# Row sums of three chunks taken by ScalarE, twelve more blocks split, column sums counted later: a nine-product graph kernel on one Trainium2 core

## The chip, the core and the metric

The kernel runs on one core of a Trainium2 chip. The metric is the device time of one execution in microseconds; the profile is one execution taken by the hardware profiler, and its span runs from the first to the last instruction. Five engines work side by side and meet by semaphores: TensorE (PE in the rows, PEld for its weight loads), VectorE (DVE), ScalarE (ACT), GpSimd (POOL, idle here) and SyncE (SP), which issues the loads.

## What is computed

`adj` is a 4096 x 4096 matrix A of float32, `x` is 4096 x 128. Four graph layers follow each other, each with a residual and a layer norm:

```python
# L0: A' = alpha*A + (1-alpha)*I;  relu((A'/rowsum(A')) @ x @ W.T + b)
# L1: x @ W_self + (A @ x / clip(rowsum(A), 1)) @ W_neigh
# L2: three rounds: v = mlp_uv(A @ u); u = mlp_vu(A @ v)     (leaky relu, biases)
# L3: (A/rowsum(A)) @ X @ W_in + (A.T/colsum(A)) @ X @ W_out
x = _layernorm(x + L0(x, adj)); x = _layernorm(x + L1(x, adj))
x = _layernorm(x + L2(x, adj)); x = _layernorm(x + L3(x, adj))
```

In all there are nine products with A or its transpose (products 0 to 8: one in L0, one in L1, five in L2, two in L3), and the sums of A's rows and columns.

## The kernel before

**Blocks.** A product's output, kept transposed as 128 features x 4096 nodes, is cut into 8 chunks of 512 nodes ("rows" 0 to 7 of a product). Each chunk sums over 8 blocks g of A, each 512 x 512, 1 MB, landing as a tile of 128 x 2048 (four quarters of 512). One load of a block is a "visit" v; `VISITS` lists them in the order of loading. A block that serves two neighbouring products is loaded once ("shared"): TensorE then takes a main "turn" for product p and later a second turn ("part", L1001 to L1003 on `ps_part`) for product p+1, whose sum is copied out by ScalarE (L758, `partial`).

**Two ways to multiply.** A *whole* block (L1007, `whole_product`) is four float32 matmuls, two records each in the profile. A *split* block (L1001 to L1003) first becomes two parts of the type fp32r: ScalarE copies it into a second buffer (`hi`, L683, or L679 in four quarters with a running sum), DVE writes the rest over the raw block (`lo`, L991), and TensorE makes three products per quarter, 12 per block. It holds two buffers of 1 MB until its last turn. Whole blocks occur in product 0 alone, those with g >= row (36 of 64).

**Sums of A.** Row sums come from product 0: DVE adds the 8 blocks of a row (L786, L791, into `acc`), folds the result (L810, L812), TensorE sums over the partitions with a column of ones ("deg", L1029), and DVE makes the inverse degree ("degree", L852 to L863). `acc` and `fold` lie on the last two of the 13 buffers, which therefore open for loads only when the last "deg" is done (`wait_free`). Column sums come with the copies of ScalarE: the copy of a block of products 0 (g < row) and 1 (g >= row) runs in four quarters with an accumulator (L679).

**Order.** Nothing is decided at run time. A class `Plan` runs a small model of three engines and the loads with hand-set costs (in ticks), and writes out the order in which PE, ACT and DVE take their work, and the buffer of every load; the engines then follow those lists and wait on semaphores. SP issues the loads in one queue, in the order of the visits, each after `wait_free` of its buffer; at most `AHEAD` = 6 loads are out whose raw block is not yet used up, and two buffers must be free (`SPARE`). After a chunk's last main turn comes its chain of steps (`CHAIN`), for product 0: "mix" (DVE, L818), "rows" (PE, L1017), "sums" (DVE, L873 to L799), "std" (ACT), "norm" (DVE, L926), "hi" (ACT, L743), "lo" (DVE, L932), and beside it the side steps fold, deg, degree.

**Start.** TensorE first runs `BLANKS` = 32 matmuls of zeros (L1083). SP loads x chunk 0, the first block in four pieces (L659), the small table `first_t`, then x chunks 1 to 7 (L652) each ahead of a block (L655). Chunks of transposed x (L667, `xt`) go in after visit 3 and after the seventh visit of each row; `later_t` (L662, 771 KB of weights) goes in after visit 8.

Of the kernel before, what the change touches and what calls it, by code (L numbers as in the profile page):

```python
# [12 lines left out]
P = 128  # L13
# [11 lines left out]
SLACK = 10  # L25
BANKS = 3
BLANKS = 32
# [5 lines left out]
KIND = [DIFF, MEAN, MLP_IN, MLP, MLP, MLP, MLP_NORM, INMSG, OUTMSG]  # L33
LN_KINDS = (DIFF, MEAN, MLP_NORM, OUTMSG)
# [41 lines left out]
def all_visits():  # L76
    cells = [[(p, *c) for c in cells_of(p)] for p in range(NPROD)]

    early = [c for c in cells[NPROD - 1] if c[1] == 0 and c[2] < NG - 1]
    cells[NPROD - 1] = [c for c in cells[NPROD - 1] if c not in early]  # L80
    mixed = []
    for c in cells[NPROD - 3]:
        mixed.append(c)
        if c[1] >= 4 and c[2] in (0, 2) and early:
            mixed.append(early.pop(0))
    cells[NPROD - 3] = mixed
    cells[NPROD - 2] = early + cells[NPROD - 2]
    return [Visit(v, p, row, g, p > 0 or g < row, shared)
            for v, (p, row, g, shared) in enumerate(c for part in cells for c in part)]
# [5 lines left out]

CHAIN = {
    DIFF: [("DVE", "mix", 4), ("PE", "rows", 4), ("DVE", "sums", 17), ("ACT", "std", 3), ("DVE", "norm", 8),
           ("ACT", "hi", 4), ("DVE", "lo", 4)],
    MEAN: [("DVE", "agg", 4), ("PE", "rows", 4), ("DVE", "sums", 17), ("ACT", "std", 3), ("DVE", "norm", 8),
           ("ACT", "hi", 4), ("DVE", "lo", 4)],  # L100
    MLP_IN: [("DVE", "agg", 4), ("PE", "lin1", 4), ("ACT", "act1", 7), ("DVE", "low1", 4), ("PE", "lin2", 3),
             ("ACT", "act2", 7), ("DVE", "low2", 4), ("PE", "lin3", 3), ("ACT", "act3", 4), ("PE", "rows", 4),
             ("ACT", "hi", 4), ("DVE", "lo", 4)],
    MLP: [("DVE", "agg", 4), ("ACT", "act1", 7), ("DVE", "low1", 4), ("PE", "lin2", 3),
          ("ACT", "act2", 7), ("DVE", "low2", 4), ("PE", "lin3", 3), ("ACT", "act3", 4), ("PE", "rows", 4),
          ("ACT", "hi", 4), ("DVE", "lo", 4)],
    MLP_NORM: [("DVE", "agg", 4), ("ACT", "act1", 7), ("DVE", "low1", 4), ("PE", "lin2", 3), ("ACT", "act2", 4),
               ("PE", "rows", 4), ("DVE", "sums", 20), ("ACT", "std", 3), ("DVE", "norm", 8), ("ACT", "hi", 4),
               ("DVE", "lo", 4)],
    INMSG: [("DVE", "agg", 4), ("PE", "rows", 4), ("DVE", "sums", 7)],  # L110
    OUTMSG: [("ACT", "agg", 4), ("PE", "rows", 4), ("DVE", "sums", 15), ("ACT", "std", 3), ("DVE", "scale", 3),
             ("ACT", "norm", 6), ("ACT", "store", 1)],
# [3 lines left out]
    DIFF: ([("DVE", "fold", 9), ("PE", "deg", 2), ("DVE", "degree", 5)], "sums"),  # L116
    MEAN: ([("PE", "turn", 2), ("ACT", "turned", 4), ("PE", "own", 4)], "sums"),
}
CHUNKS = [(p, row) for p in range(NPROD) for row in rows_of(p)]
ORDER = {pr: e for e, pr in enumerate(CHUNKS)}  # L120


class Plan:
# [5 lines left out]
    LOAD, LATENCY, SYNC, HI, LO, ACC = 13, 9, 1, 9, 10, 10  # L129
# [25 lines left out]
    def ready(self, key, late=0):  # L155
        return self.at.get(key, 1 << 30) + self.SYNC + late <= self.t

    def put(self, engine, cost, entry, key):
        self.order[engine].append(entry)
        self.free[engine] = self.t + cost  # L160
        self.at[key] = self.t + cost
# [9 lines left out]
    def open_buffers(self):  # L171

        out = []
        for b, v in enumerate(self.holder):
            if v is None and b >= BUFS - 2 and not self.ready((0, NCH - 1, "deg")):
# [5 lines left out]
    def load(self):  # L181
        while self.loads < NV:
            v = self.loads
            free = self.open_buffers()
            if len(free) < SPARE or v - AHEAD >= 0 and not self.ready(("raw", v - AHEAD)):
# [3 lines left out]
            self.load_end = max(self.t + self.LATENCY, self.load_end) + self.LOAD  # L189
# [5 lines left out]
    def step_ready(self, engine):  # L195

        for e in range(self.first_open(), min(len(CHUNKS), self.ended + NCH + 1)):
            p, row = CHUNKS[e]
            kind = KIND[p]
            side, meets = SIDE.get(kind, ([], None))  # L200
# [22 lines left out]
    def side_ready(self, e, i):  # L223
        p, row = CHUNKS[e]
        side, _ = SIDE[KIND[p]]
        if i and not self.ready((p, row, side[i - 1][1]), SLACK if side[i][0] == "PE" else 0):
            return False
        if p == 0:
            if i == 0 and not self.ready(("acc", NG * row + NG - 1)):
                return False  # L230
            return not row or i + 1 == len(side) or self.ready((p, row - 1, side[i + 1][1]))
# [7 lines left out]
    def chain_ready(self, e, i):  # L239
# [21 lines left out]
        if kind in SIDE and name == SIDE[kind][1] and not self.ready((p, row, SIDE[kind][0][-1][1])):  # L261
# [3 lines left out]
        if p == 0 and name == "norm" and row < NCH - 1 and not self.ready(("x0", row)):  # L265
# [34 lines left out]
    def pick_turn(self):  # L300

        due = [w for w in self.parts if ORDER[w.p + 1, w.row] <= self.ended]
        for part, waiting in ((True, due), (False, self.pending), (True, self.parts)):
            for w in waiting:
                if w.v >= self.loads:
# [5 lines left out]
    def pe(self):  # L311
        if self.take_step("PE"):
            return
        if self.half is None:
# [15 lines left out]
            self.put("PE", 6 if w.split else 8, ("half", u, 0), ("half", u))  # L330
# [5 lines left out]
        self.put("PE", 6 if w.split else 8, ("half", u, 1), ("turn", u))  # L336
# [6 lines left out]
        if w.split and (turn.part or not w.shared):  # L343
            self.at["gone", w.v] = end + 1
        if turn.final:
            if turn.part:
                self.at[turn.q, turn.row, "parts"] = end + 1
                self.spills.append((turn.q, turn.row))
            else:
                self.at[turn.q, turn.row, "end"] = end + 1  # L350
# [6 lines left out]
    def act(self):  # L357
# [3 lines left out]
        if pr and self.ready((*pr, "parts")) and self.ready((pr[0] - 1, pr[1], "agg" if pr[0] > 1 else "mix")):  # L361
            self.spills.pop(0)
            self.put("ACT", 4, ("spill", *pr), (*pr, "spill"))
# [3 lines left out]
        if n < NCH - 1 and self.ended >= n:  # L367
            self.put("ACT", 4, ("x0", n), ("x0_hi", n))
# [3 lines left out]
        if n < NCH and self.ended >= n and (not n or self.ready((0, n - 1, "mix"))) and self.t > 40:  # L372
            self.put("ACT", 4, ("mix_in", n), ("mix_in", n))
            self.mix_count += 1
            return
        if self.next_hi < len(self.splits):
            v = self.splits[self.next_hi]
            if self.ready(("landed", v)):
                free = self.open_buffers()
                if free:  # L380
                    self.hi_buf[v], self.before_hi[v] = free[0], self.holder[free[0]]
                    self.holder[free[0]] = v
                    self.put("ACT", 14 if VISITS[v].p < 2 else self.HI, ("hi", v), ("hi", v))
                    self.next_hi += 1

    x0_count = mix_count = x0_lo = 0
# [3 lines left out]
    def dve(self):  # L390
# [3 lines left out]
        if n < NCH - 1 and self.ready(("x0_hi", n)):  # L394
            self.put("DVE", 4, ("x0", n), ("x0", n))
            self.x0_lo += 1
            return
        v = self.next_acc
        w = VISITS[self.splits[self.next_lo]] if self.next_lo < len(self.splits) else None
        if w and self.ready(("hi", w.v)) and w.v < max(v, NCH * NG * (v >= NCH * NG) and NV):  # L400
# [3 lines left out]
        if v < NCH * NG and self.ready(("landed", v)):  # L404
            if v % NG == 0 and v and not self.ready((0, v // NG - 1, "fold")):
                return
            if v % NG == 0:
                if not self.ready(("landed", v + 1)):
                    return
                self.put("DVE", self.ACC, ("acc", v), ("acc", v + 1))  # L410
                self.at["acc", v] = self.at["acc", v + 1]
                self.next_acc += 2
            else:
                self.put("DVE", self.ACC, ("acc", v), ("acc", v))
                self.next_acc += 1

    def release(self):

        for v in range(max(0, self.loads - BUFS), self.loads):
# [8 lines left out]
    def run(self):  # L428
        while self.first_open() < len(CHUNKS):
# [5 lines left out]
            self.t += 1  # L435
            if self.t > 20000:
# [7 lines left out]
LOADED = {v: sum(RAW[i] == RAW[v] for i in range(1, v + 1)) for v in RAW}  # L444
# [12 lines left out]
N_SUMMED = sum(w.split and w.p < 2 for w in VISITS)  # L457
EARLY = (NPROD - 1, 0)


def acc_count(v):

    return (NG - 1) * (v // NG) + max(v % NG, 1)
# [11 lines left out]
def adj_resnorm(nc, x, xt, at_blocks, a_blocks, small_first, small_later, out):  # L475
    with ExitStack() as ctx:
# [42 lines left out]
        row_sum = sb("row_sum", [P, JT])  # L519
        deg = sb("deg", [P, 3, JT])  # L520
# [33 lines left out]
        acc_step = sem("acc_step")  # L554
        fold_step = sem("fold_step")
# [71 lines left out]
        def wait_free(eng, before, buf):  # L627

            if before is None:
                if buf >= BUFS - 2:  # L630
                    eng.wait_ge(deg_done, NCH)
# [15 lines left out]
        def _(sp):  # L647
            for vis in VISITS:
                v = vis.v
# [522 lines left out]
```

## Time and profile before

| | us |
|---|---|
| median of 3 runs (1762.92 to 1764.89) | 1764.45 |
| the profiled execution | 1763.1 |
| its span | 1761.3 |
| PE busy in the span | 1747.4 |
| DVE busy | 1226.6 |
| ACT busy | 933.9 |
| DMA moved | 425.83 MB, mean 242 GB/s |

The page gives busy times for the whole span; the engines' shares differ from product to product, so windows of the span are read beside it. In the page's row of slices PE stands at 9 tenths or more in all but the last.

### The profile page before, as it was taken

Reading aid. Unit: us, or ns where it says so; the run is one execution under the profiler, and the core shown is the slowest. Engines: PE = TensorE matmul, PEld = TensorE weight load, DVE = VectorE, ACT = ScalarE, POOL = GpSimd, SP = SyncE. Lnnn points to the kernel's source line nnn. Section 1 sums busy time; section 2 is a strip of 40 time slices with the busy share of each in tenths; the row PEclk is TensorE's granted clock in tenths of the full one; section 3 lists DMA queues with packets and bytes.
Section 4 is the critical chain, followed back from the end, with each engine's and each line's share of the span. In section 5 each row is a group of like instructions: output and inputs, shape, how many; then the busy total and the mean of one; then the engine's idle time right before and its main releaser. Section 6 shows DMA issues by size and latency. Waiting matters only on the chain.

```text
span 1761.3 us, 19540 instructions
## 1 busy us (share of the span) xinstructions
PE 1747.4 (99%) x7800; PEld 1406.2 (80%) x7800; DVE 1226.6 (70%) x1267; ACT 933.9 (53%) x1184; POOL 0.2 (0%) x4
## 2 busy tenths in 40 slices
PE   9999999999999999999999999999999999999998
PEld 5467788888888888888888888888888888888886
DVE  5998989876575446555475547554588666889986
ACT  0223355645465445645465546554556445667775
POOL 0000000000000000000000000000000000000000
PEclk9999999999999999999999999999999999999999
DMA  9865556545575457465565657364666567999994
GB/s 376 349 240 194 199 226 253 193 166 193 199 279 213 167 201 263 160 235 210 193 242 191 230 199 288 144 239 167 241 237 218 212 239 295 381 374 343 381 383 158
DMA packets 64651, 425.83 MB, mean 242 GB/s; under 512 B 6832, under 2 KB 11056, under 8 KB 13744
## 3 DMA queue, kind: packets, MB, share of 16 engines
q1 hardware_dynamic: 60336, 422.48, 63.5%
q10 hardware_dynamic: 4224, 2.10, 0.4%
q8 instruction: 62, 1.02, 0.2%
q14 instruction: 29, 0.24, 0.0%
HBM read 422.45 MB, written 2.10 MB: 241 GB/s over the span
## 4 chain that ended last, share of the span: by engine, by line
PE 96%; DMA 1%; SPq 1%; DVE 1%; ACT 0%; issue 0%; DVEq 0%; ACTq 0%
PE ps_main L1001 18%; PE ps_main L1003 18%; PE ps_main L1002 18%; PE ps_part L1001 9%; PE ps_part L1003 9%; PE ps_part L1002 9%; PE ps_main L1007 5%; PE ps_rows L1017 4%; DMA land<-in_at 1%; PE ps_h L1012 1%; PE ps_h L1011 1%; PE ps_h L1013 1%; PE ps_h L1001 0%; PE ps_h L1002 0%; PE ps_h L1003 0%; PE ps_h L1049 0%
## 5 line engine op out<-in xcount | busy, mean ns | idle before, releaser
L991 DVE TENSOR_TENSOR pool<-land,pool 128x2048 fp32r<-128x2048 f32 x362 | 822.9, 2288 | 315.7 <-ACT pool L683 273.1
L683 ACT CAST pool<-land 128x2048 fp32r<-128x2048 f32 x298 | 568.8, 1912 | 344.9 <-PE ps_part L1003 182.0
L1001 PE MATMUL ps_main<-pool,x_hi 128*128 128x512 f32 x1416 | 558.6, 394 | 0.0
L1003 PE MATMUL ps_main<-pool,x_lo 128*128 128x512 f32 x1416 | 551.7, 390 | 0.0
L1002 PE MATMUL ps_main<-pool,x_hi 128*128 128x512 f32 x1416 | 551.3, 389 | 0.0
L1003 PEld LDWEIGHTS ps_main<-pool,x_lo 128*128 128x128 f32 x1416 | 265.7, 188 | 56.2
L1001 PEld LDWEIGHTS ps_main<-pool,x_hi 128*128 128x128 f32 x1416 | 266.0, 188 | 55.8 <-issue 1.4
L1002 PEld LDWEIGHTS ps_main<-pool,x_hi 128*128 128x128 f32 x1416 | 266.0, 188 | 55.5 <-issue 1.7
L1001 PE MATMUL ps_part<-pool,x_hi 128*128 128x512 f32 x712 | 282.8, 397 | 0.7 <-DVE x_lo L932 0.7
L1003 PE MATMUL ps_part<-pool,x_lo 128*128 128x512 f32 x712 | 277.5, 390 | 0.0
L1002 PE MATMUL ps_part<-pool,x_hi 128*128 128x512 f32 x712 | 277.2, 389 | 0.0
L679 ACT ACTIVATE pool<-land 128x512 fp32r<-128x512 f32 x256 | 158.1, 620 | 127.4 <-PE ps_part L1003 63.3
L1001 PEld LDWEIGHTS ps_part<-pool,x_hi 128*128 128x128 f32 x712 | 133.8, 188 | 29.6 <-issue 1.9
L1002 PEld LDWEIGHTS ps_part<-pool,x_hi 128*128 128x128 f32 x712 | 133.8, 188 | 28.8 <-issue 1.9
L1003 PEld LDWEIGHTS ps_part<-pool,x_lo 128*128 128x128 f32 x712 | 133.6, 188 | 28.3
L1007 PE MATMUL ps_main<-land,x_res 128*128 128x512 f32 x288 | 126.6, 593 | 0.0
L791 DVE TENSOR_TENSOR acc<-acc,land 128x2048 f32<-128x2048 f32 x48 | 109.6, 2284 | 8.1 <-DMA land<-in_at 7.5
L1007 PEld LDWEIGHTS ps_main<-land,x_res 128*128 128x128 f32 x288 | 53.9, 190 | 61.3 <-issue 60.8
L932 DVE TENSOR_TENSOR x_lo<-ps_rows,x_hi 128x512 fp32r<-128x512 f32 x32 | 22.0, 688 | 44.1 <-ACT x_hi L743 44.1
L758 ACT COPY partial<-ps_part 128x512 f32<-128x512 f32 x37 | 21.8, 589 | 53.1 <-PE ps_part L1003 52.8
L714 ACT ACTIVATE h_hi<-agg,later_t 128x512 fp32r<-128x512 f32 x32 | 23.1, 721 | 50.6 <-DVE agg L841 47.2
L679 ACT ACTIVATION_READ_ACCUMULATOR pool<-land 128x1 f32 x256 | 48.0, 187 | 0.0
(111 smaller groups left out, 890.1 us busy)
## 6 DMA issues: line engine op xcount, KB each, us to landing
land<-in_at SPq DMA_DIRECT2D x333, 1024.0 KB, 4.9
land<-in_a SPq DMA_DIRECT2D x64, 1024.0 KB, 6.5
x_res<-in_x SPq DMA_DIRECT2D x8, 256.0 KB, 11.2
out<-h ACTq DMA_DIRECT2D x8, 256.0 KB, 6.2
land<-in_at SPq DMA_DIRECT2D x4, 256.0 KB, 5.2
agg<-in_xt SPq DMA_DIRECT2D x4, 256.0 KB, 9.2
h<-in_xt SPq DMA_DIRECT2D x4, 256.0 KB, 10.6
later_t<-in_later SPq DMA_DIRECT2D x1, 771.0 KB, 21.0
```

The lines of the kernel that those rows point to most:

```text
L679: last = nc.scalar.activation(pool[:, HI[v], own], loaded(v)[:, own], ACT.Copy, accum_out=col_part[:, jt:jt + 1])
L683: nc.scalar.copy(pool[:, HI[v], :], loaded(v)).then_inc(act_groups, 1)
L714: nc.scalar.activation(h1_hi[:, :], new, ACT.Prelu, bias=bias, alpha=SLOPE)
L758: nc.scalar.copy(partial[:, row % (NCH - 1), :], ps_part[j % 2][:, :]).then_inc(part_copied, 1)
L791: nc.vector.tensor_tensor(acc[:, :], acc[:, :], loaded(v), ALU.add).then_inc(acc_step, 1)
L932: nc.vector.tensor_tensor(chunk(x_lo[target(p)], row), new, chunk(x_hi[target(p)], row).bitcast(F32), ALU.subtract).then_inc(x_done, 1)
L991: nc.vector.tensor_tensor(pool[:, RAW[v], :], loaded(v), pool[:, HI[v], :].bitcast(F32), ALU.subtract).then_inc(lo_done, 1)
L1001: nc.tensor.matmul(bank[:, :], tile(hi, jt), block_hi, start=t.first and j == 0, stop=False)
L1002: nc.tensor.matmul(bank[:, :], tile(hi, jt), block_lo, start=False, stop=False)
L1003: return nc.tensor.matmul(bank[:, :], tile(lo, jt), block_hi, start=False, stop=t.final and j == GJ - 1)
L1007: return nc.tensor.matmul(bank[:, :], tile(x_res, jt), loaded(t.v)[:, j * CH:(j + 1) * CH], start=t.first and j == 0, stop=t.final and j = ...
L1017: last = nc.tensor.matmul(tile(ps, q), tile(lhs, q), weight, start=True, stop=True)
```

## The change

1. **Rows 3, 5 and 7 of product 0** (`SUMMED`) no longer have their row sums made by DVE and TensorE. Two halves of four quarters each are loaded once more, from A stored by rows, 24 loads of 1 MB in all; ScalarE sums each over its 2048 elements in one activation with an accumulator (`sum_part`), and "degree" adds the two halves. `SEQ` is the new order of loads: after every second visit of rows 2 to 7 of product 0 comes one such load. Such a load is four runs of 2 KB per partition.
2. **Split blocks.** The whole blocks of those three rows (5 + 3 + 1) and blocks (4,4), (6,6) and (6,7) are split: 12 more.
3. **Column sums** are counted in products 2 (g < row) and 3 (g >= row); the copies of products 0 and 1 become single copies, and `column_degrees` moves to product 4.
4. **Norm of product 0** moves from DVE to a short "scale" on DVE and four activations on ScalarE.
5. **Loads**: `later_t` goes in at visit 24, the transposed x chunks after visit 7 and after the fourth visit of each row from 1 on. `BLANKS` is 14. The last two buffers open after row 6.
6. **The planner** counts in ns, in steps of 25, with new costs, and splits of x are made as x lands.

```diff
-SLACK = 10
+SLACK = 2300
-BLANKS = 32
+BLANKS = 14
+SUMMED = (3, 5, 7)
+MORE = ((4, 4), (6, 6), (6, 7))
...
-    return [Visit(v, p, row, g, p > 0 or g < row, shared)
+    return [Visit(v, p, row, g, p > 0 or g < row or row in SUMMED or (row, g) in MORE, shared)
...
+for _w in VISITS:
+    SEQ.append(_w.v)
+    if _w.p == 0 and _w.v % 2 and (_w.row in SUMMED or _w.row + 1 in SUMMED):
+        _own = _w.row in SUMMED
+        SEQ.append(SUM_ID[_w.row + (not _own), int(_own), _w.v % NG // 2])
...
+def counted(w):
+    return w.p == 2 and w.g < w.row or w.p == 3 and w.g >= w.row
...
-    LOAD, LATENCY, SYNC, HI, LO, ACC = 13, 9, 1, 9, 10, 10
+    STEP = 25
+    LOAD, LATENCY, SYNC, PE_LATENCY = 2540, 2000, 60, 190
+    HI, HI_SUM, LO, ACC, SUM, SMALL = 1920, 3250, 2300, 2300, 2110, 700
+    SPLIT_HALF, WHOLE_HALF = 1362, 1716
...
-            for vis in VISITS:
-                v = vis.v
+            for v in SEQ:
                 wait_free(sp, PLAN.before_raw[v], RAW[v])
+                if v >= NV:
+                    row, h, j = SUMS[v - NV]
+                    whole = a_blocks[h * GJ:(h + 1) * GJ, row][:, :, j * CH:(j + 1) * CH].rearrange("g p f -> p g f")
+                    sp.dma_start(land[:, RAW[v], :].rearrange("p (g f) -> p g f", f=CH), whole).then_inc(raw_in[RAW[v]], 16)
+                    continue
...
-                if v == NG:
+                if v == 3 * NG:
                     sp.dma_start(later_t[:, :], small_later).then_inc(small_later_in, 16)
-                if v == 3 or vis.p == 0 and v % NG == 6 and vis.row < NCH - 1:
-                    row = 0 if v == 3 else vis.row + 1
+                if v == NG - 1 or vis.p == 0 and v % NG == 3 and vis.row:
+                    row = 0 if v == NG - 1 else vis.row
                     if row >= 2:
                         sp.wait_ge(mix_ready, row - 1)
...
-                if vis.p < 2:
+                if counted(vis):
                     for j in range(GJ):
...
+                elif what == "sum":
+                    v = which[0]
+                    wait_landed(act, v)
+                    nc.scalar.activation(loaded(v), loaded(v), ACT.Copy,
+                                         accum_out=sum_part[:, v - NV:v - NV + 1]).then_inc(sums_done, 1)
...
-                    if e == 2 * NCH:
+                    if e == 4 * NCH:
                         column_degrees()
...
+                    if row in SUMMED:
+                        k = 2 * GJ * SUMMED.index(row)
+                        dve.wait_ge(sums_done, k + 2 * GJ)
+                        nc.vector.tensor_tensor(own, sum_part[:, k:k + GJ], sum_part[:, k + GJ:k + 2 * GJ],
+                                                ALU.add).then_inc(deg_step, 1)
```

## Rows read from the trace of the kernel before

**Rows 1.** The page's first part: busy us, share, instructions of each engine.
```profile
span 1761.3 us, 19540 instructions
PE 1747.4 (99%) x7800; PEld 1406.2 (80%) x7800; DVE 1226.6 (70%) x1267; ACT 933.9 (53%) x1184; POOL 0.2 (0%) x4
```
**Rows 2.** PE's waits, longest first: us in total, times, longest.
```profile
PE ps_rows L1017 <- DVE h L818: 2.0, 1, 2.0
...
PE ps_h L1038 <- ACT h L692: 0.8, 1, 0.8
...
```
**Rows 3.** Timeline of PE, 0 to 47 us: start, us, work, idle before.
```profile
1.05 10.28 PE L1083 MATMUL ps_h<-pre 128*128 128x128 f32 x64 [1.05 <-DVE pre L970]
11.16 27.63 PE L1007 MATMUL ps_main<-land,x_res 128*128 128x512 f32 x64
38.63 0.95 PE L1029 MATMUL ps_h<-ones,fold 128*128 128x1 f32 x8
39.44 3.68 PE L1007 MATMUL ps_main<-land,x_res 128*128 128x512 f32 x8
45.14 1.13 PE L1017 MATMUL ps_rows<-first_t,h 128*128 128x128 f32 x8 [2.02 <-DVE h L818]
```
**Rows 4.** The chain, 1700 to 1735 us, its two "rows" steps: start, us.
```profile
1709.09 0.89 PE ps_rows L1017 x8
...
1731.76 0.89 PE ps_rows L1017 x8
```
**Rows 5.** Timeline of DVE, 11 to 45 us: sums of row 0, the mix.
```profile
12.26 2.29 DVE L786 TENSOR_TENSOR acc<-land 128x2048 f32<-128x2048 f32 x1 [2.37 <-DMA land<-in_at]
15.28 2.29 DVE L791 TENSOR_TENSOR acc<-acc,land 128x2048 f32<-128x2048 f32 x1 [0.73 <-DMA land<-in_at]
18.45 2.29 DVE L791 TENSOR_TENSOR acc<-acc,land 128x2048 f32<-128x2048 f32 x1 [0.88 <-DMA land<-in_at]
...
33.56 2.29 DVE L791 TENSOR_TENSOR acc<-acc,land 128x2048 f32<-128x2048 f32 x1 [2.65 <-DMA land<-in_at]
...
40.47 2.29 DVE L786 TENSOR_TENSOR acc<-land 128x2048 f32<-128x2048 f32 x1 [2.63 <-DMA land<-in_at]
...
44.24 0.75 DVE L818 SCALAR_TENSOR_TENSOR h<-ps_main,first_t,h 128x512 f32<-128x512 f32 x1
```
**Rows 6.** The page's groups by line: count, busy us, mean ns, idle before.
```profile
L991 DVE TENSOR_TENSOR pool<-land,pool 128x2048 fp32r<-128x2048 f32 x362 | 822.9, 2288 | 315.7 <-ACT pool L683 273.1
L683 ACT CAST pool<-land 128x2048 fp32r<-128x2048 f32 x298 | 568.8, 1912 | 344.9 <-PE ps_part L1003 182.0
```
**Rows 7.** Product 0: busy (instructions) of PE, PEld, DVE, ACT, POOL; clock, DMA, GB/s.
```profile
46.00:73.00 27.00, 27.00 (x84) 14.04 (x83) 26.50 (x32) 5.74 (x13) 0.00 (x0) 1.00 1.02 420
...
104.00:141.00 37.00, 37.00 (x134) 23.64 (x133) 33.59 (x45) 11.27 (x31) 0.00 (x0) 1.00 0.61 235
```
**Rows 8.** Groups by line and shape, ACT, 46 to 73 us: one counted copy.
```profile
L679 ACT ACTIVATE pool<-land 128x512 fp32r<-128x512 f32 x4 | 2.5, 619 | 3.0 <-DMA land<-in_at 3.0
```
**Rows 9.** Timeline of ACT at the end: a norm made by ACT.
```profile
1756.86 1.65 ACT L702 ACTIVATE h<-pre,shift,rstd 128x128 f32<-128x128 f32 x4 [0.44 <-DVE shift L919]
```
**Rows 10.** Line L659, the first block's four pieces: issue, time to landing.
```profile
L659 SPq DMA_DIRECT2D land<-in_at x4: 421/428/432, 1.2 to 2.6; - x4
...
DMA to landing us min/median/max: 4.1/5.2/6.1
```
**Rows 11.** Windows of product 3 and of rows 3 to 5 of product 8.
```profile
693.00:885.00 192.00, 192.00 (x881) 159.63 (x879) 109.13 (x71) 105.81 (x92) 0.00 (x0) 1.00 0.57 211
1642.00:1709.00 67.00, 67.00 (x305) 55.74 (x305) 58.99 (x66) 49.35 (x41) 0.00 (x0) 1.00 0.99 383
```
**Rows 12.** Windows at the start: PE's busy us (instructions) first.
```profile
1.00:7.00 6.00, 5.95 (x28) 5.95 (x29) 0.01 (x2) 1.64 (x2) 0.00 (x0) 1.00 0.75 219
7.00:11.00 4.00, 4.00 (x37) 4.00 (x37) 0.85 (x2) 0.00 (x0) 0.00 (x0) 1.00 1.00 358
```
**Rows 13.** SP's waits, the longest: us in total, times, longest.
```profile
SPq L655 <- PE ps_part L1003: 840.2, 176, 17.6
```

More of the change, by code:

```diff
@@ L93 @@
 NV = len(VISITS)
-CHAIN = {
[L97 to L112, printed above, removed]
@@ new lines @@
+ADDED_ROWS = [row for row in range(NCH) if row not in SUMMED]
+ADDED_IN = {row: [w.v for w in VISITS if w.p == 0 and w.row == row] for row in ADDED_ROWS}
+ADDED = [v for row in ADDED_ROWS for v in ADDED_IN[row]]
+SUMS = [(row, h, j) for row in SUMMED for h in range(2) for j in range(GJ)]
+SUM_ID = {what: NV + k for k, what in enumerate(SUMS)}
+SEQ = []
+for _w in VISITS:
[3 more added lines that the diff above has]
+        SEQ.append(SUM_ID[_w.row + (not _own), int(_own), _w.v % NG // 2])
@@ L113, with side_of @@
 }
 SIDE = {
-    DIFF: ([("DVE", "fold", 9), ("PE", "deg", 2), ("DVE", "degree", 5)], "sums"),
-    MEAN: ([("PE", "turn", 2), ("ACT", "turned", 4), ("PE", "own", 4)], "sums"),
-}
+    DIFF: ([("DVE", "fold", 2000), ("PE", "deg", 950), ("DVE", "degree", 1200)], "sums"),
+    MEAN: ([("PE", "turn", 450), ("ACT", "turned", 620), ("PE", "own", 890)], "sums"),
+}
+def side_of(p, row):
+    steps, meets = SIDE.get(KIND[p], ([], None))
+    return (steps[-1:] if p == 0 and row in SUMMED else steps), meets
@@ L181, in load @@
     def load(self):
-        while self.loads < NV:
-            v = self.loads
+        while self.loads < len(SEQ):
+            v = SEQ[self.loads]
             free = self.open_buffers()
-            if len(free) < SPARE or v - AHEAD >= 0 and not self.ready(("raw", v - AHEAD)):
+            if len(free) < SPARE or self.loads >= AHEAD and not self.ready(("raw", SEQ[self.loads - AHEAD])):
                 return
@@ L228, in side_ready @@
         if p == 0:
-            if i == 0 and not self.ready(("acc", NG * row + NG - 1)):
-                return False
-            return not row or i + 1 == len(side) or self.ready((p, row - 1, side[i + 1][1]))
+            name = side[i][1]
+            if name == "degree":
+                if row in SUMMED and not self.ready(("sum", SUM_ID[row, 1, GJ - 1])):
+                    return False
+                return not row or self.ready((p, row - 1, "sums"))
+            if name == "fold" and not self.ready(("acc", ADDED_IN[row][-1])):
+                return False
+            if name == "deg":
+                return not row or self.ready((p, row - 1, "degree"))
+            i = ADDED_ROWS.index(row)
+            return not i or self.ready((p, ADDED_ROWS[i - 1], "deg"))
         if i == 0 and not self.ready((0, row, "norm")):
@@ L264, in chain_ready @@
             return False
-        if p == 0 and name == "norm" and row < NCH - 1 and not self.ready(("x0", row)):
+        if p == 0 and name == "scale" and not self.ready(("x0", row)):
             return False
@@ L304, in pick_turn @@
             for w in waiting:
-                if w.v >= self.loads:
+                if ("landed", w.v) not in self.at:
                     break
@@ L335, in pe @@
         w = VISITS[turn.v]
-        self.put("PE", 6 if w.split else 8, ("half", u, 1), ("turn", u))
+        self.put("PE", self.SPLIT_HALF if w.split else self.WHOLE_HALF, ("half", u, 1), ("turn", u))
         end = self.free["PE"]
@@ L403, in dve @@
             return
[L404 to L413, printed above, removed]
+        if not left:
+            return
+        v = ADDED[self.next_acc]
+        i = ADDED_ROWS.index(VISITS[v].row)
+        if v % NG:
+            if self.ready(("landed", v)):
                 self.put("DVE", self.ACC, ("acc", v), ("acc", v))
                 self.next_acc += 1
+        elif self.ready(("landed", v + 1)) and (not i or self.ready((0, ADDED_ROWS[i - 1], "fold"))):
+            self.put("DVE", self.ACC, ("acc", v), ("acc", v))
+            self.at["acc", v + 1] = self.at["acc", v]
+            self.next_acc += 2
     def release(self):
-        for v in range(max(0, self.loads - BUFS), self.loads):
+        for v in SEQ[max(0, self.loads - BUFS):self.loads]:
+            if v >= NV:
+                if ("sum", v) in self.at:
+                    self.at["raw", v] = self.at["gone", v] = self.at["sum", v]
+                continue
             w = VISITS[v]
@@ L456, with added_place @@
 NEEDS = {u: k for k, u in NEEDS.items()}
-N_SUMMED = sum(w.split and w.p < 2 for w in VISITS)
+N_COUNTED = sum(w.split and w.p < 4 for w in VISITS)
 EARLY = (NPROD - 1, 0)
+def added_place(row):
+    return ADDED_ROWS.index(row)
 def acc_count(v):
-    return (NG - 1) * (v // NG) + max(v % NG, 1)
+    return (NG - 1) * added_place(VISITS[v].row) + max(v % NG, 1)
 def count(kinds, e):
```

129 lines of the change are left out of this document (84 added, 45 removed).

## The prediction, as it was recorded before the run

> **What bounds the kernel now.** I read the page's busy times first: TensorE is busy 1747.4 of 1761.3 us [rows 1]. A busy TensorE proves little by itself, so the second view is its own list of waits: once the products run, the longest is 2.0 us, the other five are 0.8 us or less [rows 2]. The timeline adds the start: blank products to 11.2 us, then eight blocks without a gap, then the 2.02 us hole [rows 3]. So the time is the sum of TensorE's work, a start of 11.2 us and a last norm and store behind the last product. Work taken from TensorE comes off one for one, as long as nothing else runs out; what can run out is the DMA queue in product 0, to which the change adds 24 loads.
>
> **The change, part by part.**
>
> *Twelve more blocks of product 0 are split.* A whole block is 8 matmul records: eight blocks fill 11.16 to 38.63 us, 27.47/8 = 3.43 us each [rows 3]. A split block is 12 matmuls: in product 8 one row is 8 blocks and a step of 0.89 us between two such steps 22.67 us apart, so (22.67-0.89)/8 = 2.72 us [rows 4]. 12 x 0.71 = **-8.5 us**, all on the path.
>
> *Row sums of rows 3, 5, 7 leave DVE and TensorE.* TensorE loses three "deg" steps, each 38.63 to 39.44 = 0.81 us [rows 3]: **-2.4 us**. DVE loses 7 additions a row (2.29 us each, the rows of 2.29 in [rows 5]) and gains 5, 3 and 1 subtractions of 2.29 us [rows 6]; in row 3 of product 0 it was busy 33.6 of 37 us [rows 7], so it gets room. ScalarE instead makes 24 sums over 128x2048. Not one is in the trace; the nearest rows are the copy of the same shape, 1912 ns [rows 6], and four counted quarters, 2.5 us [rows 8]. I take 2.1 us, between them and nearer to the single instruction.
>
> *ScalarE in its fullest row.* Row 3 had 11.27 us busy with three counted blocks [rows 7]; without them (3 x 2.5) 3.8 us remain. After: 8 copies x 1.91 + 4 sums x 2.1 + 3.8 + the norm that moves to it from DVE (1.65 us for four [rows 9]) = 29 us against 31 us of TensorE. It just fits; elsewhere it has 10 us to spare.
>
> *The 24 loads.* A row of product 0 from row 2 on takes 12 MB where it took 8. A block lands in 2.50 us (1.0486 MB at 420 GB/s [rows 7]). The new loads come in 2 KB runs, as the x chunks do: block plus a 256 KB chunk is 18.45-15.28 = 3.17 us [rows 5], so 0.67 us per chunk and 2.7 us per sum load. Bounds: 2.5 us (as a block), and 4.5 us: the first block came in four such pieces, which landed 4.1 to 6.1 us after issues from 1.2 to 2.6 us [rows 10], three pieces in 3.4 us on a queue that had just started. I take 2.7, the steady row. A row's loads are then 8 x 2.5 + 4 x 2.7 + 0.67 = 31.4 us. TensorE's own row, with shared blocks counted twice, 0.9 for "rows" and 0.81 for "deg" where it stays, is 33.3, 30.9, 36.6, 36.4, 39.9 and 41.8 us for rows 2 to 7. Only rows 2 and 3 are close: 64.2 us of TensorE against 62.8 + 1.9 us (the later_t load of 771 KB, moved here from row 1) = 64.7 us of DMA. The lead covers that: row 1's last block lands by about 53 us while TensorE enters row 2 at about 65 us, 12 us less the 4.2 us of copy and subtraction. TensorE also has the second turns of shared blocks as filler. Split blocks hold two buffers where a whole one held one, and only 11 of 13 are open before row 6's fold, so I charge **+2 us** of new waits. Bounds: 0, and 11 us if a sum load took 4.5 us (row 38.7 us: late by 7 after the lead in rows 2 and 3, by 2 in each of rows 4 and 5).
>
> Here a rule of the Trainium skill speaks against the change: "DMA: Bandwidth & Descriptors", section "Where 436 GB/s comes from", puts the limit of one core's reads from HBM at about 358 GB/s. The trace holds 420 GB/s for 27 us [rows 7] and 383 GB/s for 67 us in product 8 [rows 11]. By that rule a load would be 2.93 us, the twelve of a row 35.2 us, and the time that of the first rival.
>
> *The start.* BLANKS falls from 32 to 14. The blanks ran at half clock first: 28 records in 6 us, then 37 in 4 us [rows 12], which are the 1.2 and 2.4 GHz levels. Fourteen blanks are 28 records and end at 7.1 us. The first block's pieces land from 5.3 to 8.7 us [rows 10], so it is done at about 10.7 us; block 1 lands at 12.26 us, where DVE's sum of blocks 0 and 1 starts [rows 5]. From there TensorE (3.43 us a block) is slower than the loads (3.17 us), so row 0 ends at 12.26 + 7 x 3.43 = 36.3 us, not 38.6: **-2.3 us**. Block 7 is needed at 32.8 us; it landed at 33.56, with two 256 KB loads of transposed x ahead of it [rows 5], which now go behind: 31.1 to 32.2 us. Bounds: 0 (the clock falls in the gap, rival C) and -4.1 us (nothing waits for block 1).
>
> *The 2.02 us hole.* The mix of row 0 started at 44.24 us because DVE sat in the sum of blocks 8 and 9, which waited for block 9 until 40.47 [rows 5]. The new planner counts nanoseconds and the x chunks. By its costs block 9 still comes just ahead of the mix, so part stays; "rows" now follows half a block and "deg". **-1.5 us** (0 to -2).
>
> *What I cost at nothing.* Column sums move from products 0 and 1 to 2 and 3: 36 counted blocks of product 3 cost ScalarE 36 x (2.5-1.91) = 21 us more, 106 becomes 127 of 192 us [rows 11]. That cover is wide, but the steps between two layers queue behind a copy that is 0.6 us longer; gone, it would cost a few tenths at each boundary. The transposed x loads and later_t change places in SP's order; nobody needs them within 10 us, and the wait on mix_ready ahead of the former, with all later loads behind it, asks for a step that is done a row earlier. Earlier x splits sit on an idle ScalarE. The norm on ScalarE lengthens row 7's chain by some 0.3 us and spares a hop.
>
> *Sum:* -8.5 - 2.4 - 2.3 - 1.5 + 2.0 = -12.7 us. The profiled execution took 1763.1 us for a span of 1761.3; it becomes 1750.4. The median of the runs shown, 1764.45, lies 1.35 us above it: **1751.7 us** (0.7% less).
>
> **Rivals.**
>
> A. *The loads are slower than 2.5 to 2.7 us.* For it: the queue is as long as TensorE's work in rows 2 and 3, and no row shows four runs 8 MB apart. Against it: 420 GB/s in [rows 7]. At 2.93 us a load, rows 2 and 3 are 73 us against 64, less the lead: +6 us, 1757; with sum loads of 4.5 us, 1760.
>
> B. *Buffers (slower than before).* SP waits longest for buffers that TensorE's second turns free, 840.2 us in all [rows 13]. If split blocks waiting for their second turn hold the buffers, loads are issued late and the queue idles; in row 3 it was busy 0.61 [rows 7]. Rows 2 to 7 need 6 x 31.4 + 1.9 = 190 us of DMA between 53 us and about 277 us (TensorE ends row 7 at 65 + 218.9 = 284 us and wants its last block some 7 us earlier): a share of 0.85. At 0.80 the 12.7 us are gone; at 0.75 the same loads take 253 us: +29 - 2, 1778. Against it: in product 8 every block is split, one per 2.8 us, with the queue at 0.99 and TensorE without a hole [rows 11], but with 13 buffers and no second turns.
>
> C. *The start gives nothing.* After 14 blanks and one block TensorE idles 1.6 us; if it then works at half clock for 6 us, as at the start [rows 12], it loses 3 us: 1754.5. Against it: the 2.02 us hole [rows 3] left the granted clock at 1.00 [rows 7]. By "TensorE: Matmul & The Clock Gate", section "What's actually happening", "the default state is throttled, and activity releases the throttle"; whether this gap brings the lower level back no row here shows.
>
> D. *No new wait at all*, and the hole closes: 1748.
>
> **How the numbers follow.** Forecast 0.66 (1748.5 to 1755), A 0.10, B 0.12, C 0.06, D 0.06. The measurement can tell 0.2%, 3.5 us, from no change: faster means under 1760.9, slower over 1768. All but B is faster: 0.88; B's near end is the same, 0.04; the rest of it slower, 0.08. The range 1747.5 to 1760 takes in the bounds of the sum loads and leaves out B's long end.
>
> **What would show it.** L1007's matmuls fall from 288 to 192, the deg matmuls from 64 to 40; the first product starts near 7 us, row 0 ends near 36. ScalarE's sums last 2.0 to 2.2 us. Between 53 and 277 us the queue moves 78 MB, near 350 GB/s, and TensorE's waits in product 0 stay below 4 us. Wrong would be: TensorE idle in rows 2 to 5 with DVE's or ScalarE's blocks late, or a queue well under 0.85 there.

## The result: 1.5% slower, and the profile after

The changed kernel takes 1790.72 us (median of 4 runs, 1787.87 to 1794.04) against 1764.4: a ratio of 1.0151 with a 95% interval of 1.0132 to 1.017. The forecast was 1751.7, between 1747.5 and 1760. The profiled execution took 1789.89 us, its span is 1788.1.

The page's first part and TensorE's list of waits in the first 320 us, where product 0 runs, answer to [rows 1] and [rows 2]:

```profile
span 1788.1 us, 19571 instructions
PE 1741.1 (97%) x7788; PEld 1411.1 (79%) x7788; DVE 1199.6 (67%) x1229; ACT 1015.9 (57%) x1277; POOL 0.2 (0%) x4
```
```profile
PE ps_main L1082 <- DVE pool L1072: 23.7, 11, 4.9
PE ps_rows L1098 <- DVE h L891: 5.4, 2, 3.7
PE ps_main L1088 <- DMA land<-in_at: 3.3, 3, 2.2
```

TensorE is busy 6 us less than before and yet the span is 27 us longer. It now waits for split blocks (L1072 is DVE's subtraction, L991 before) eleven times, 23.7 us in all, where before no such wait stood in its list. Four windows of product 0, and then the four stretches of it in which the clock was at its lower level (busy us and instructions of PE, PEld, DVE, ACT, POOL; granted clock; DMA share; GB/s), answer to [rows 7]:

```profile
46.00:73.00 27.00, 27.00 (x82) 13.98 (x81) 25.78 (x37) 6.26 (x9) 0.00 (x0) 1.00 1.00 360
73.00:104.00 31.00, 29.39 (x107) 18.55 (x106) 24.08 (x27) 18.57 (x19) 0.00 (x0) 1.00 0.94 361
104.00:141.00 37.00, 30.31 (x118) 23.24 (x117) 21.61 (x36) 23.14 (x23) 0.00 (x0) 0.91 0.94 322
141.00:175.00 34.00, 27.37 (x96) 18.66 (x95) 27.53 (x29) 18.91 (x20) 0.00 (x0) 0.90 0.83 285
```
```profile
120.30:127.10 6.80, 4.92 (x12) 3.81 (x12) 4.81 (x3) 6.46 (x10) 0.00 (x0) 0.50 0.97 348
161.20:168.00 6.80, 5.08 (x12) 4.01 (x13) 6.70 (x5) 5.53 (x8) 0.00 (x0) 0.50 0.96 285
209.00:212.40 3.40, 3.40 (x9) 2.66 (x9) 1.93 (x1) 0.00 (x0) 0.00 (x0) 0.50 0.99 287
314.80:318.20 3.40, 2.96 (x11) 2.80 (x12) 1.17 (x5) 1.39 (x1) 0.00 (x0) 0.50 0.13 48
```

In the window from 104 to 141 us no engine is full: TensorE is busy 30.3 of 37 us, ScalarE 23.1, DVE 21.6. The queue nearly is: its engines are busy 0.94 of the time. But there, and in the two windows before, it moves only 322 to 361 GB/s, where [rows 7] had 420 at a full queue. So the loads look slow rather than late. Which ones, ScalarE's timeline shows: where a row names the DMA as what ended the idle time, ScalarE starts as the block or sum load lands (start, us, work, idle before and what ended it):

```profile
125.07 1.91 ACT L830 ACTIVATE land<-land 128x2048 f32<-128x2048 f32 x1 [0.32 <-DMA land<-in_a]
126.89 0.19 ACT L830 ACTIVATION_READ_ACCUMULATOR land<-land 128x1 f32 x1
127.52 1.91 ACT L750 CAST pool<-land 128x2048 fp32r<-128x2048 f32 x1 [0.45 <-DMA land<-in_at]
130.02 1.92 ACT L750 CAST pool<-land 128x2048 fp32r<-128x2048 f32 x1 [0.59 <-DMA land<-in_at]
134.11 1.92 ACT L830 ACTIVATE land<-land 128x2048 f32<-128x2048 f32 x1 [2.17 <-DMA land<-in_a]
135.94 0.18 ACT L830 ACTIVATION_READ_ACCUMULATOR land<-land 128x1 f32 x1
136.55 1.91 ACT L750 CAST pool<-land 128x2048 fp32r<-128x2048 f32 x1 [0.43 <-DMA land<-in_at]
```

Blocks (in_at) land 2.45, 2.50 and 2.44 us after the load ahead of them; the sum load (in_a) lands 4.09 us after it. Over product 0 the same can be read from the landings in the trace, each counted from the landing ahead of it where the load had been issued before that: 22 sum loads took 2.6 to 6.5 us each, median 5.1, mean 4.9; the blocks' median is 2.49. Later medians of a load are counted in the same way. The sum itself costs ScalarE 1.92 us and a read of the accumulator that partly overlaps it: 2.0 us.

What was predicted of the start and the first rows came: the "rows" step of row 1 stands 4.3 us earlier than before (67.7 against 72.0 us). From row 2 on the sum loads set in, and the step of row 7 stands 16.3 us later (315.2 against 298.9).

### The profile page after: what moved, and what is told of

The parts are those of the page before. It is cut to its first block, busy times and chain, and to the rows that moved or that the text cites. A ratio compares the mean times of both kernels' runs of the same rounds, so it can differ in the third digit from the quotient of the medians.

```text
span 1788.1 us, 19571 instructions
## 1 busy us (share of the span) xinstructions
PE 1741.1 (97%) x7788; PEld 1411.1 (79%) x7788; DVE 1199.6 (67%) x1229; ACT 1015.9 (57%) x1277; POOL 0.2 (0%) x4
## 4 chain that ended last, share of the span: by engine, by line
PE 85%; DMA 9%; DVE 3%; ACT 1%; SPq 1%; issue 1%; DVEq 0%; ACTq 0%
PE ps_main L1082 17%; PE ps_main L1083 17%; PE ps_main L1084 17%; PE ps_part L1082 8%; PE ps_part L1083 8%; PE ps_part L1084 8%; DMA land<-in_at 6%; PE ps_rows L1098 3%; DMA land<-in_a 3%; DVE pool L1072 2%; PE ps_h L1092 1%; PE ps_h L1093 1%; PE ps_h L1094 1%; ACT pool L750 1%; DVE acc L864 1%
## 5 line engine op out<-in xcount | busy, mean ns | idle before, releaser
L1072 DVE TENSOR_TENSOR pool<-land,pool 128x2048 fp32r<-128x2048 f32 x374 | 853.6, 2289 | 417.6 <-ACT pool L750 299.5
L750 ACT CAST pool<-land 128x2048 fp32r<-128x2048 f32 x310 | 593.1, 1914 | 363.7 <-PE ps_part L1084 179.4
L1082 PE MATMUL ps_main<-pool,x_hi 128*128 128x512 f32 x1464 | 581.9, 397 | 27.4 <-DVE pool L1072 24.5
L1083 PE MATMUL ps_main<-pool,x_hi 128*128 128x512 f32 x1464 | 572.6, 391 | 0.0
L1084 PE MATMUL ps_main<-pool,x_lo 128*128 128x512 f32 x1464 | 572.4, 391 | 0.0
L1082 PEld LDWEIGHTS ps_main<-pool,x_hi 128*128 128x128 f32 x1464 | 276.5, 189 | 91.1 <-DVE pool L1072 27.5
L1084 PEld LDWEIGHTS ps_main<-pool,x_lo 128*128 128x128 f32 x1464 | 276.2, 189 | 58.2
L1083 PEld LDWEIGHTS ps_main<-pool,x_hi 128*128 128x128 f32 x1464 | 276.7, 189 | 56.6 <-issue 1.7
L830 ACT ACTIVATE land<-land 128x2048 f32<-128x2048 f32 x24 | 46.0, 1916 | 86.6 <-DMA land<-in_a 86.6
L1088 PE MATMUL ps_main<-land,x_res 128*128 128x512 f32 x192 | 84.0, 594 | 3.3 <-DMA land<-in_at 3.3
L864 DVE TENSOR_TENSOR acc<-acc,land 128x2048 f32<-128x2048 f32 x30 | 68.6, 2287 | 8.9 <-DMA land<-in_at 8.8
L1088 PEld LDWEIGHTS ps_main<-land,x_res 128*128 128x128 f32 x192 | 36.0, 190 | 47.6 <-issue 42.0
L782 ACT ACTIVATE h_hi<-agg,later_t 128x512 fp32r<-128x512 f32 x32 | 23.1, 723 | 56.8 <-DVE agg L914 54.1
```

The lines of the kernel that those rows point to most:

```text
L750: nc.scalar.copy(pool[:, HI[v], :], loaded(v)).then_inc(act_groups, 1)
L782: nc.scalar.activation(h1_hi[:, :], new, ACT.Prelu, bias=bias, alpha=SLOPE)
L830: nc.scalar.activation(loaded(v), loaded(v), ACT.Copy, accum_out=sum_part[:, v - NV:v - NV + 1]).then_inc(sums_done, 1)
L864: nc.vector.tensor_tensor(acc[:, :], acc[:, :], loaded(v), ALU.add).then_inc(acc_step, 1)
L1072: nc.vector.tensor_tensor(pool[:, RAW[v], :], loaded(v), pool[:, HI[v], :].bitcast(F32), ALU.subtract).then_inc(lo_done, 1)
L1082: nc.tensor.matmul(bank[:, :], tile(hi, jt), block_hi, start=t.first and j == 0, stop=False)
```

## The experiments

Theory L: the sum loads are slow because of how they read memory, and that alone turns the gain into a loss. Rival B, the recorded one: buffers held by split blocks keep the queue idle, whatever a load takes. A third cause turned up on the way: an order planned for quicker loads than it gets.

**The same loads from contiguous memory.**

```diff
-                    whole = a_blocks[h * GJ:(h + 1) * GJ, row][:, :, j * CH:(j + 1) * CH].rearrange("g p f -> p g f")
-                    sp.dma_start(land[:, RAW[v], :].rearrange("p (g f) -> p g f", f=CH), whole).then_inc(raw_in[RAW[v]], 16)
+                    sp.dma_start(land[:, RAW[v], :], a_rows[SUMMED.index(row), h, j]).then_inc(raw_in[RAW[v]], 16)
+    ar_d = give("ar", adj.reshape(NCH, GJ, P, 2, GW)[list(SUMMED)].transpose(0, 3, 1, 2, 4))
```

> The changed kernel with one thing else: the 24 sum loads read a second copy of A's rows 3, 5 and 7 that lies in memory as each load wants it (8 KB per partition in one run, 1 MB in all), not four runs of 2 KB that lie 8 MB apart. Same bytes, same buffers, same order, same sums. Theory L (the four far runs make a sum load slow, 4.9 us on average in the changed kernel against 2.5 us for a block): a sum load lands 2.5 us after the load before it, TensorE's waits in product 0 fall from 35 us to under 5, the clock stays at its upper level, and the time is 1748 to 1754 us. Theory B (buffers held by split blocks and by sums keep the queue idle): the loads are quicker but issued as late; waits of 20 us or more stay and the time is above 1775 us.

Measured: 1749.14 us, ratio 0.9919 (0.9904 to 0.9934). A sum load's median is 2.49 us. In the whole of product 0 one wait for a split block is left, and the clock stays at its upper level there:

```profile
PE ps_main L1081 <- DVE pool L1071: 0.5, 1, 0.5
```

Buffers, counts and order are those of the changed kernel, so B falls, and theory L stands: 41.6 us hang on where 24 MB lie.

**Four pieces of 256 KB.** (The count of landings that a reader waits for is changed to match; not shown.)

```diff
+                    for g in range(GJ):
+                        sp.dma_start(land[:, RAW[v], g * CH:(g + 1) * CH],
+                                     a_blocks[h * GJ + g, row][:, j * CH:(j + 1) * CH]).then_inc(raw_in[RAW[v]], 16)
```

> The changed kernel with each sum load issued as four loads of 256 KB, one per column chunk, so the four runs that lie 8 MB apart are no longer fetched side by side; each is 128 runs of 2 KB, 8 KB apart. Theory L1 (the distance of 8 MB between runs that are fetched together is what costs): four pieces take 4 x 0.67 = 2.7 us and the time is 1750 to 1757 us. Theory L2 (runs of 2 KB at a pitch of 8 KB are slow by themselves): a sum load stays near 4.9 us and the time near 1790 us. Theory B: above 1775 us whatever the loads take.

Measured: 1785.26 us, 1.0124 (1.0104 to 1.0143). The four pieces are no quicker than the one load: from the landing ahead of them to the last of the four the median is 5.2 us. This looked like L2 (short runs at a pitch of 8 KB), but the pieces were issued some 0.5 us apart and landed some 1.8 us apart, so all four were out together; it left open which property costs. The next runs take the properties one by one.

**Runs of 2 KB, end to end.** Only the host's layout of the copy differs from the first experiment: four chunks of 256 KB, 128 runs of 2 KB each.

```diff
+                    whole = a_rows[SUMMED.index(row), h, j].rearrange("g p f -> p g f")
+    ar_d = give("ar", adj.reshape(NCH, GJ, P, 2, GJ, CH)[list(SUMMED)].transpose(0, 3, 1, 4, 2, 5))
```

> The changed kernel, its 24 sum loads still of 512 runs of 2 KB, but from a copy of the rows in which each chunk's 128 runs lie end to end (2 KB apart) and the four chunks of a load 256 KB apart. If runs of 2 KB are slow by themselves, a load stays near 4.9 us and the time near 1790 us. If it is where the runs lie (8 KB apart, 8 MB between chunks), a load takes 2.7 us as the x chunks do, and the time is 1749 to 1756 us. I expect the second.

Measured: 1749.71 us, 0.9916 (0.9903 to 0.993); a load's median is 2.70 us. The length of the runs costs 0.2 us a load, as the x chunks in [rows 5] said.

**Runs of 2 KB, 8 KB apart, chunks 1 MB apart.**

```diff
+                    whole = a_rows[SUMMED.index(row), h][:, :, j * CH:(j + 1) * CH].rearrange("g p f -> p g f")
+    ar_d = give("ar", adj.reshape(NCH, GJ, P, 2, GJ, CH)[list(SUMMED)].transpose(0, 3, 4, 2, 1, 5).reshape(len(SUMMED), 2, GJ, P, GW))
```

> The changed kernel, its 24 sum loads still of 512 runs of 2 KB at a pitch of 8 KB, but from a copy in which the four chunks of a load lie 1 MB apart, not 8 MB. If the pitch of 8 KB between the runs of one chunk is what costs, a load stays near 4.9 us and the time near 1790 us. If the 8 MB between chunks are, it falls to 2.7 us and 1749 to 1756 us. The four separate pieces were as slow as the one load, which speaks for the pitch.

Measured: 1748.63 us, 0.9911 (0.9897 to 0.9924), within the noise of the two copies before it; a load's median is 2.67 us. The first three windows again, now with quick loads:

```profile
46.00:73.00 27.00, 27.00 (x82) 14.05 (x81) 26.45 (x38) 8.27 (x11) 0.00 (x0) 1.00 1.02 410
73.00:104.00 31.00, 31.00 (x116) 20.31 (x116) 27.38 (x35) 19.39 (x20) 0.00 (x0) 1.00 1.01 396
104.00:141.00 37.00, 37.00 (x147) 26.74 (x146) 30.45 (x45) 26.12 (x29) 0.00 (x0) 1.00 1.01 398
```

The queue moves 396 to 410 GB/s at a full share, and TensorE has no hole in them. The pitch of 8 KB is innocent, against what the four pieces had seemed to say. The distance between the chunks is left.

**Chunks exactly 8 MB apart, in a copy; then 8 MB and 4 KB.** The two differ in one number, the 1024 floats of padding; the diff is that of the second, the first has 2097152 alone.

```diff
+    own = adj.reshape(NCH, GJ, P, 2, GJ, CH)[list(SUMMED)].transpose(4, 0, 3, 2, 1, 5).reshape(GJ, -1)
+    far = np.zeros((GJ, 2097152 + 1024), np.float32)
+    far[:, :own.shape[1]] = own
```

> The changed kernel, its sum loads from a copy of the rows built like the near one, 512 runs of 2 KB at a pitch of 8 KB, but with exactly 8 MB between the four chunks of a load, as in the changed kernel. If that distance is the cause, a load is slow again (4 us or more) and the time near 1785 to 1792 us; if something else about the stored matrix was, it stays at 2.7 us and 1749 us. I expect the first.

> As the run before, with 8 MB and 4 KB between the chunks. If it is the power of two in the distance that makes the four runs of a partition meet in one part of the memory, 4 KB more cures it: 2.7 us a load, 1748 to 1752 us. If the distance itself costs (far rows of the memory), it stays slow, near 1785 us or more. I expect the first.

Measured: 1789.16 us (1.014, 1.0125 to 1.0155) with exactly 8 MB, median load 5.2 us; 1750.50 us (0.9926, 0.9909 to 0.9943) with 4 KB more, median load 2.69 us. So it is neither the matrix, nor the run length, nor the pitch, nor the distance as such, but that the four runs of a partition lie a round 8 MB apart. What in the memory makes that slow, no run shows.

**The matrix itself, padded.** No copy, A by rows stored with 4 KB behind each column chunk.

```diff
+    a = np.zeros((NCH, NG * P * GW + 1024), np.float32)
+    a[:, :NG * P * GW] = blocks(adj, np).reshape(NCH, -1)
+    a_d = give("a", a)[:, :NG * P * GW].rearrange("c (g p f) -> c g p f", g=NG, p=P)
```

> The changed kernel with A by rows stored so that its column chunks lie 8 MB and 4 KB apart instead of 8 MB: no second copy, no other change, the same 24 loads out of the same matrix that product 8 reads. By the runs before, a sum load then takes 2.7 us and the time is 1748 to 1752 us; if the stored matrix itself (its place, or its other readers) had a part in the slow loads, they stay above 3 us and the time above 1755 us.

Measured: 1750.81 us, 0.9925 (0.9911 to 0.9938); median load 2.69 us. 4 KB of padding per chunk turn a change that loses 1.5% into one that gains 0.75%.

**The planner told the truth.** The loads stay slow; only the model's price of a sum load changes, and with it the three orders and the buffers.

```diff
-            more = self.LOAD // 4 if v < NG or v < NCH * NG and v % NG == 3 else 0
+            more = 2400 if v >= NV else self.LOAD // 4 if v < NG or v < NCH * NG and v % NG == 3 else 0
```

> The changed kernel whose planner is told that a sum load takes 4.94 us instead of 2.54; the loads themselves are as slow as before. It tells how much of the loss is an order planned for faster loads. Theory L: product 0 needs 64 x 2.5 + 24 x 4.9 + some 7 = 285 us of loads, as much as TensorE's work there, so the loads bound product 0 whatever the order; a better order saves 3 to 12 us: 1778 to 1787 us. If the order were the cause, the time would fall below 1765 us.

Measured: 1760.35 us, 0.9987 (0.9978 to 0.9996), 18 us under my expectation. Sum loads are still slow (median 4.4 us), and yet 30 us of the loss are gone. I had expected the loads to bound product 0 in any order; they did not.

**Quick loads in the order for slow loads.** The near copy and the told planner together.

> The changed kernel with the quick sum loads (chunks 1 MB apart, 2.7 us a load) and the order planned for slow ones (4.94 us). With the other three it gives the four cases of loads and order: slow loads and the order for quick ones 1790.7, slow loads and the order for slow ones 1760.4, quick loads and the order for quick ones 1748.6 us. If the order for slow loads is no worse by itself, this one gives 1748 to 1752 us, and an order that expects late loads costs nothing; if it wastes TensorE's time, 1755 us or more.

Measured: 1758.95 us, 0.9971 (0.9959 to 0.9983). The four cases:

| us | order for 2.54 us | order for 4.94 us |
|---|---|---|
| quick loads (2.7 us) | 1748.6 | 1759.0 |
| slow loads (4.4 to 4.9 us) | 1790.7 | 1760.4 |

With quick loads the order that expects slow loads costs 10 us; with slow loads it saves 30. In it slow loads cost 1.4 us by the medians, 3 us by the ratios, whose intervals overlap; in the order for quick loads they cost 42. So the loss is not the queue's capacity alone: it is slow loads met by an order that cannot give way. (An order here is all that the planner writes: three lists and the buffers.)

The 10 us can be found in the profile of the told planner with the near copy. TensorE waits four times for split blocks, 6.5 us in all, and the clock is at its lower level in three stretches of 3.4 us, which cost some 5 us if TensorE does half its work in them. The first of these stretches follows the wait for block 1, 2.14 us:

```profile
12.70:16.20 3.50, 3.50 (x5) 1.35 (x4) 3.35 (x3) 0.72 (x2) 0.00 (x0) 0.51 1.01 419
```

SP's waits in the first 330 us (320 for the near copy) show one path of the 42 us, loads that wait for the buffer of a sum not yet made (L830): the changed kernel, then the told planner, then the near copy in the order for quick loads:

```profile
SPq L722 <- ACT land L830: 36.3, 5, 10.5
SPq L715 <- ACT land L830: 32.1, 5, 11.4
```
```profile
SPq L722 <- ACT land L830: 17.2, 5, 5.8
SPq L715 <- ACT land L830: 3.2, 2, 1.7
```
```profile
SPq L722 <- ACT land L830: 18.1, 5, 6.7
SPq L715 <- ACT land L830: 10.4, 4, 5.3
```

68 us of such waits against 20 and 29. ScalarE's list waits likewise in the order it was given: 86.6 us for sum loads in the changed kernel, 40.3 under the told planner, with the copies that TensorE needs standing behind each sum. How the 42 us divide between the two paths was not tried.

**No sum loads at all, the same 12 blocks split.**

```diff
-SUMMED = (3, 5, 7)
-MORE = ((4, 4), (6, 6), (6, 7))
+SUMMED = ()
+MORE = ((3, 3), (3, 4), (3, 5), (3, 6), (3, 7), (5, 5), (5, 6), (5, 7), (7, 7), (4, 4), (6, 6), (6, 7))
```

> The changed kernel with no row summed by ScalarE: the same 12 blocks are split, but DVE and TensorE make all row sums again, and the 24 loads are gone. Theory L: without the loads the waits of product 0 go; but DVE now has both an addition and a subtraction of 2.29 us for each of the 12 blocks, and in row 3 (8 subtractions, 7 additions, some 9 us of steps) is busy about 43 us against 31 us of TensorE, so 5 to 15 us of waits come from DVE; three deg steps of 0.81 us return; 1755 to 1768 us. Theory B (splitting alone fills the buffers): waits of 20 us or more, above 1775 us, with the queue waiting for TensorE.

Measured: 1770.81 us, 1.0044 (1.0027 to 1.0061), 3 us above my bracket. The window of row 3 and TensorE's first wait:

```profile
104.00:141.00 37.00, 32.94 (x137) 23.96 (x136) 35.96 (x27) 13.37 (x14) 0.00 (x0) 1.00 0.58 230
```
```profile
PE ps_main L1082 <- DVE pool L1072: 10.2, 5, 3.8
```

DVE is busy 36 of 37 us there, the queue 0.58: here DVE is the bound, and TensorE waits 10.2 us for its blocks. So without the sums on ScalarE the 12 split blocks do not pay; in the changed kernel's same window DVE has 15 us to spare.

**The start alone, on the kernel before.**

```diff
-BLANKS = 32
+BLANKS = 14
...
-                if v == NG:
+                if v == 3 * NG:
```

(and the places of the transposed x chunks)

> The kernel before with the changed start alone: 14 blank products, the transposed x chunks and the later_t table in their new places in the queue. Theory: row 0 ends 2.3 us earlier and the 2.02 us hole behind it closes in part, and all of that reaches the end, since the rest of the kernel is TensorE's: 1 to 4.3 us faster. Rival: the loads of product 0 give it back (TensorE waits for block 9 or later ones in row 1): no difference.

Measured: 1760.55 us, 0.9981 (0.9972 to 0.999): 3.4 us, 1.8 to 4.9. TensorE's last instruction is 2.3 us earlier in the profiled executions, the term of the sum; the hole behind row 0 stays at 1.98 us, so that part of the gain comes with the new planner and not with the start.

**The column sums alone, on the kernel before.** (The planner's price of the counted copies moves with them; not shown.)

```diff
-                if vis.p < 2:
+                if counted(vis):
...
-                    if e == 2 * NCH:
+                    if e == 4 * NCH:
```

> The kernel before with one part of the change alone: the column sums are counted with the copies of products 2 (g < row) and 3 (g >= row), no longer with those of products 0 and 1. The prediction took this at nothing: ScalarE gets 36 x 0.56 = 20 us more in product 3 and is busy some 126 of 192 us, TensorE stays without a hole: within 0.2% of the kernel before. Rival: the longer copies delay the steps between two layers and TensorE waits at each product's end: 3 to 6 us slower.

Measured: 1765.86 us, 1.0009 (1.0 to 1.0018): 1.6 us slower by the ratio, 0 to 3.2. TensorE's list now begins:

```profile
PE ps_rows L1021 <- DVE h L822: 2.7, 1, 2.7
PE ps_main L1005 <- DVE x_lo L936: 2.6, 1, 2.6
```

The second stands at 699 us, between products 2 and 3: the longer copies hold up the steps there, as the rival said, at one of the boundaries and not at each. The first wait cost nothing that lasted, for the "rows" step of row 7 stands at 298.9 us, as before.

## Why the prediction was wrong, point by point

**The step that failed: "I take 2.7, the steady row."** The price of a sum load was taken from the x chunks, which also come in runs of 2 KB. The near copy, the dense copy and the padded matrix show that price to be right for the run length: 2.67 to 2.70 us. What I had named in rival A, that no row shows four runs 8 MB apart, was the thing that mattered, and it measured 5.1 us (median), above my upper bound of 4.5. A bound taken from the first block's pieces covers only what these rows share with the new load: not its addresses. The Trainium skill has a measurement of this kind, which I did not weigh: "DMA: Bandwidth & Descriptors", section "Latency and other measured facts", has copies within HBM whose partitions' rows lie a large power of two apart run at half their rate (103 GB/s at 8 MiB, 207 at 512 KiB), and a pad of 4 KiB on 4 MiB restore it. This case agrees, though here it is the runs of one partition that lie apart, in loads into SBUF: 1.05 MB in 4.9 us are 214 GB/s at 8 MB, in 2.7 us 390 GB/s with 4 KB more. At 1 MB no loss was seen here.

**The consequence failed too: "the second turns of shared blocks as filler", bound 11 us.** For loads of 4.5 us I had 11 us of loss. The measured loss for 4.9 us is 41.6 us. TensorE's order is a written list; at 117.8 us it stood 4.4 us before one split block, and nothing in its list could come forward. My ledger of rows counted work that an engine choosing at run time could have done. That the told planner's 1760.4 comes near my 1760 proves nothing, since its order costs 10 us even with quick loads.

**A loss I had left out.** With the waits the clock came down. Four stretches, 20.4 us, ran at the lower of its two levels, with 16.4 us of TensorE's work in them: some 8 us lost (records start 0.43 us apart there instead of 0.23). Some 30 us of waits in product 0 behind the start and these 8 make 38 of the 41 us of span that lie between the changed kernel (1788.1) and the near copy (1747.0). Rival C had the clock fall at the start. There it stayed up in the changed kernel, behind a wait of 2.19 us for block 1; it fell for 3.4 us in the told planner with the near copy, behind 2.14 us, and for 6.8 us in the four-piece kernel, behind 2.7 us:

```profile
11.80:18.60 6.80, 6.18 (x8) 2.56 (x9) 5.79 (x4) 1.24 (x2) 0.00 (x0) 0.50 1.02 423
```

The half clock of the first blanks is read from the pace of their records alone; the granted clock prints 1.00 in both windows of [rows 12]. In the changed kernel the 28 records ended at 5.9 us, not at 7.1, which changed nothing for block 1.

**Rival A** had the right place and far too small a price. A limit of about 358 GB/s, which I had given it as its mechanism, is not what slowed the loads: [rows 7] had 420, and the near copy moves the same bytes at 396 to 410 GB/s in its full windows. So the rule that the Trainium skill states in "DMA: Bandwidth & Descriptors", section "Where 436 GB/s comes from", does not hold for these stretches. Over the whole of product 0 the near copy has TensorE busy 281 of 284 us:

```profile
0.00:284.00 284.00, 280.63 (x1118) 202.63 (x1119) 230.40 (x282) 158.67 (x158) 0.20 (x4) 1.00 0.92 357
```

**Rival B** gave the right sign for a reason that the runs refute: with quick loads the same buffers are enough, and of SP's 68 us of waits on sums 29 are left.

**What held.** Twelve whole blocks and three deg steps fewer: L1088 has 192 matmul records and the deg step 40. The start: block 1's products began at 12.17 us as forecast (12.26), and with the hole behind row 0 closed to 0.14 us row 1 stands 4.3 us earlier, against 2.3 + 1.5 us forecast. ScalarE's sums: 2.0 us against 2.1. The later_t and transposed x loads in their new places: TensorE waits for none of them. The moved column sums were perhaps not quite free: 1.6 us (0 to 3.2) instead of nothing. The sum with loads of 2.7 us was 1751.7 us; the kernels with quick loads take 1748.6 to 1750.8. Of the 2 us that I had charged for new waits, 0.5 us came in the near copy. That is near rival D, whose 1748 should read 1749.2 by the sum (no waits, and the last 0.5 us of the hole closed); in rival C, 1751.7 and 3 us are 1754.7.

## What to carry to other kernels

Price a new load by its addresses, not by its bytes and run length alone: if the pieces that one transfer fetches together lie a large power of two apart (8 MB here; 1 MB did no harm), measure it, or pad the array by 4 KB first, which here was worth 40 us. A hand-planned order has no slack for a wrong price: check each new price in the planner against one trace, since a slow load here cost far more through the order than through the queue. Count the clock with the waits: here some 30 us of waits of TensorE cost some 8 us more through it.

## What the runs showed that I had not expected

- Four runs of 2 KB per partition that lie 8 MB apart load 1 MB in 4.9 us; with 1 MB, or 8 MB and 4 KB, between them in 2.7 us; a contiguous megabyte takes 2.49 us. Splitting the load into four does not help.
- The same slow loads cost 42 us in one order and 1 to 3 us in another, and the patient order costs 10 us with quick loads.
- The clock fell to its lower level for 3.4 or 6.8 us, in or just behind waits of 3.0 to 4.9 us of product 0. The length of a wait does not tell it alone: one of 2.96 us at 231 us left it up in the same kernel, and 2.14 and 2.19 us for block 1 went either way in two kernels. In the kernel before a wait of 2.02 us behind row 0 had left it up; with the column sums moved, one of 2.66 us at the same place was followed by a stretch at 0.57 of full speed:

```profile
45.00:49.00 4.00, 4.00 (x12) 2.57 (x12) 3.90 (x2) 1.78 (x2) 0.00 (x0) 0.57 1.02 424
```
